# The second layer's bias added by GpSimd, and a power moved between two scatters

### What is the reference?

```python
x1 = layernorm(x)                                    # no weights
agg = epsilon * x1 + einsum('bnm,bmd->bnd', adj, x1)
h = silu(rmsnorm(agg @ W1 + b1, rms_weight))         # 128 -> 512
x = x + h @ W2 + b2                                  # 512 -> 128

y = layernorm(x)
h = rmsnorm(y, ln1_w)
q, k, v = rope(h @ wq.T), rope(h @ wk.T), h @ wv.T   # 4 heads, 2 kv heads, head size 32
y = y + softmax(causal(q @ k.T / sqrt(32))) @ v @ wo.T
flat = rmsnorm(y, ln2_w)
weights = two largest of softmax(flat @ router_w.T), divided by their sum   # 8 experts
out = sum over e of weights[e] * ((silu(flat @ w1[e].T) * (flat @ w3[e].T)) @ w2[e].T)
return x + y + out
```

### What does the change do?

TensorE's two bf16 products and the prologue that built their operands go. The first product of each quarter of the output now opens its part of the bank. GpSimd gets a step `add_b2`, which adds b2 to the group's rows of x once their normalized copy is made; it stands ahead of `rstd_1`. VectorE's addition to x waits for it too. On GpSimd the step `rstd_2` (the power of the inner norm, L450), which stood behind the eight scatters, now stands between the seventh and the eighth.

```diff
--- before.py
+++ after.py
@@ -98,10 +98,6 @@
         before_bf = sb("before_bf", [128, 128], BF16)
         mask_rows = sb("mask_rows", [128, COLS], BF16)
         b1g_sq = sb("b1g_sq", [128, GNN_CHUNKS])
-        b2_left = sb("b2_left", [128, 2, DIM])
-        b2_terms = sb("b2_terms", [128, 2, DIM], BF16)
-        b2_bf = sb("b2_bf", [128, DIM], BF16)
-        sum_terms = sb("sum_terms", [128, 128], BF16)
         gram = sb("gram", [128, DIM])
         gram_b = sb("gram_b", [128, 1])
         ms_base = sb("ms_base", [128, 1])
@@ -413,6 +409,12 @@
                 pool.tensor_tensor(x1_of(d), x1_of(d), x2[:].rearrange("p b c -> p (b c)"), ALU.add
                                    ).then_inc(S("xs_done"), 1)
 
+            def add_b2(a):
+                pool.wait_ge(S("ln1_done"), a + 1)
+                x1 = x1_of(a).rearrange("p (b d) -> p b d", b=PER_GROUP)
+                pool.tensor_tensor(x1, x1, b2g.unsqueeze(1).to_broadcast([128, PER_GROUP, DIM]), ALU.add
+                                   ).then_inc(S("b2_added"), 1)
+
             def rstd_1(z):
                 pool.wait_ge(S("mv1_done"), z + 1)
                 pool.tensor_tensor(var1[:], mv1[:, :, 1], ln_eps[:], ALU.add).then_inc(S("var1_done"), 1)
@@ -486,9 +488,12 @@
                                    rrms2[:].unsqueeze(2).to_broadcast([128, PER_GROUP, EXPERTS]), ALU.mult
                                    ).then_inc(S("exponents_done"), 1)
 
-            def scatter(d):
+            def scatter_most(d):
                 scatter_first(d)
-                scatter_second(d)
+                scatter_choice(d, 1, range(PER_GROUP - 1))
+
+            def scatter_last(d):
+                scatter_choice(d, 1, range(PER_GROUP - 1, PER_GROUP))
 
             def scatter_first(d):
                 pool.wait_ge(S("slot_done"), d + 1)
@@ -500,8 +505,8 @@
             def scatter_second(d):
                 scatter_choice(d, 1)
 
-            def scatter_choice(d, k):
-                for n in range(PER_GROUP):
+            def scatter_choice(d, k, batches=range(PER_GROUP)):
+                for n in batches:
                     pool.indirect_dma_start(t["sorted"][:],
                                             bass.IndirectOffsetOnAxis(ap=slot_of(d)[:, n, k:k + 1], axis=0),
                                             rows_of(d)[:, n, :], None).then_inc(scattered_of(d, n, k), 16)
@@ -516,13 +521,13 @@
                     for late in range(GROUPS - 3, GROUPS):
                         scatter_second(late)
 
-            pipelined(pool, [("D", tokens_step), ("D", sums_out), ("Z", rstd_1), ("A", rrms_1),
-                             ("B", ratio_2), ("Z", add_epsilon), ("B", ln_logits_out), ("D", scatter), ("A", rstd_2),
+            pipelined(pool, [("D", tokens_step), ("D", sums_out), ("A", add_b2), ("Z", rstd_1), ("A", rrms_1),
+                             ("B", ratio_2), ("Z", add_epsilon), ("B", ln_logits_out), ("D", scatter_most), ("A", rstd_2), ("D", scatter_last),
                              ("C", rrms_2)],
 
                       [("D", last_steady_steps), ("D", scatter_first), ("B", ratio_2), ("B", ln_logits_out),
                        ("C", sums_out), ("C", rrms_2), ("C", tokens_step), ("D", last_second)],
-                      first_steps=[("A", rrms_1), ("Z", rstd_1), ("Z", add_epsilon), ("A", rstd_2)],
+                      first_steps=[("A", rrms_1), ("Z", rstd_1), ("A", add_b2), ("Z", add_epsilon), ("A", rstd_2)],
                       once={0: gnn_weights})
 
 
@@ -731,19 +736,6 @@
                 dve.tensor_scalar(ms_base[:], ms_base[:], 1.0 / GNN_HID, RMS_EPS, ALU.mult, ALU.add
                                   ).then_inc(S("prep"), 1)
 
-                dve.wait_ge(gnn_in, 16)
-                terms = [slice(32 * n, 32 * n + 32) for n in range(4)]
-                dve.memset(b2_terms[terms[3], :, :], 0.0)
-                dve.memset(sum_terms[:], 1.0 / 32)
-                for n in range(3):
-                    left = b2g if n == 0 else b2_left[:, n - 1, :]
-                    for two in range(2):
-                        dve.tensor_copy(b2_terms[terms[n], two, :], left[terms[n], :])
-                    if n < 2:
-                        dve.tensor_copy(b2_bf[:], left).then_inc(S("b2_steps"), 1)
-                        dve.wait_ge(S("b2_steps"), 2 * n + 1)
-                        dve.tensor_tensor(b2_left[:, n, :], left, b2_bf[:], ALU.subtract).then_inc(S("b2_steps"), 1)
-                        dve.wait_ge(S("b2_steps"), 2 * n + 2)
                 dve.wait_ge(attention_in, 16)
                 half = HEAD_DIM // 2
                 dve.tensor_scalar(wq, wq, norm1[:, 0:1], HEAD_DIM ** -0.5, ALU.mult, ALU.mult)
@@ -830,6 +822,7 @@
 
                 x1 = x1_of(a, half * COLS // 2, (half + 1) * COLS // 2)
                 dve.wait_ge(S("gnn_psum"), 2 * a + half + 1)
+                dve.wait_ge(S("b2_added"), a + 1)
                 dve.tensor_tensor(x1, pa[half][:, 0:COLS // 2], x1, ALU.add).then_inc(S("x1_done"), 1)
 
             def x1_first(a):
@@ -1217,15 +1210,11 @@
                     pe.matmul(pa[c % 2][:], w1g[:, cols(c)], agg[:], start=True, stop=True).then_inc(S("hid_psum"), 1)
 
             def gnn_out(a):
-                for half in range(2):
-                    pe.wait_ge(S("scaled_done"), 4 * a + 3 + half)
-                    pe.matmul(pa[half][:, 0:COLS // 2], sum_terms[:], b2_terms[:].rearrange("p r d -> p (r d)"),
-                              start=True, stop=False)
                 pe.wait_ge(S("silu_done"), 4 * a + 4)
                 for n in range(PER_GROUP):
                     for c in range(GNN_CHUNKS):
                         last = pe.matmul(pa[n // 2][:, cols(n % 2)], hid[:, c, cols(n)], w2g[:, c, :],
-                                         start=False, stop=(n % 2 == 1 and c == GNN_CHUNKS - 1))
+                                         start=(c == 0), stop=(c == GNN_CHUNKS - 1))
                     if n % 2:
                         last.then_inc(S("gnn_psum"), 1)
 
```

### What does the profiler show before the change?

How to read it: one execution, slowest core, us unless ns; L and a number is a source line. 1 busy time by engine, 2 the same in 40 slices (tenths; PEclk the granted TensorE clock), 3 DMA queues, 4 the chain that set the end, 5 groups by cost and what they waited for, 6 DMA issues and landing times. The chain is left out here.

```text
span 1375.7 us, 43982 instructions
## 1 busy us (share of the span) xinstructions
PE 1307.0 (95%) x11300; PEld 1093.8 (80%) x11301; DVE 942.1 (68%) x3210; ACT 1098.9 (80%) x2987; POOL 1026.9 (75%) x1179
## 2 busy tenths in 40 slices
PE   6999999999999999999997499999999999999996
PEld 4676767677766676767775399999999999999996
DVE  4789999999997999999987344444444444444443
ACT  2799999999997999999997477777777777777774
POOL 3378888888877888888886677777777777777775
PEclk9999999999998999999999699999999999999998
DMA  2712111111111111111211244444444444444443
GB/s 105 246 55 68 53 65 54 64 52 66 50 66 43 67 52 65 54 64 52 66 37 41 81 64 62 62 62 62 62 62 69 72 62 62 62 62 62 62 62 37
DMA packets 124181, 89.88 MB, mean 65 GB/s; under 512 B 17264, under 2 KB 111088, under 8 KB 123888
## 3 DMA queue, kind: packets, MB, share of 16 engines
q0 software_dynamic: 47072, 35.03, 17.9%
q1 hardware_dynamic: 76208, 53.23, 13.2%
q10 hardware_dynamic: 864, 1.19, 0.3%
HBM read 41.75 MB, written 47.64 MB: 65 GB/s over the span
## 5 line engine op out<-in xcount | busy, mean ns | idle before, releaser
L535 POOL DMA_INDIRECT out<-rope_q,token x270 | 420.1, 1556 | 158.2 <-issue 124.5
L696 ACT ACTIVATE hid<-w13e,attention_pack 128x768 f32 x270 | 252.6, 936 | 141.3 <-issue 132.9
L1105 DVE TENSOR_TENSOR probsT<-pb,probsT 128x384 f32<-128x384 f32 x270 | 150.5, 558 | 283.9 <-ACT probsT L711 278.7
L505 POOL DMA_INDIRECT sorted<-rows,slot x240 | 234.2, 976 | 81.8 <-issue 78.9
L1357 PE MATMUL pb<-tokT,hid 128*128 128x128 f32 x1620 | 229.9, 279 | 1.2 <-ACT tokT L703 1.0
L1362 PE MATMUL pb<-tokT,hid 128*128 128x128 f32 x1620 | 226.1, 276 | 0.0
L1357 PEld LDWEIGHTS pb<-tokT,hid 128*128 128x128 f32 x1620 | 203.7, 193 | 6.2 <-issue 2.2
L1362 PEld LDWEIGHTS pb<-tokT,hid 128*128 128x128 f32 x1620 | 203.8, 193 | 0.0
L610 ACT ACTIVATE probs<-pb,neg_max 128x128 f32<-128x128 f32 x512 | 182.3, 406 | 0.4
L711 ACT ACTIVATE probsT<-pb 128x384 f32<-128x384 f32 x270 | 127.1, 471 | 2.2 <-PE pb L1357 2.2
L1227 PEld LDWEIGHTS pa<-gnn_pack,hid 128*128 128x128 f32 x1024 | 116.7, 192 | 14.6 <-ACT hid L580 14.6
(11 more groups left out here) (208 smaller groups left out, 2713.7 us busy)
## 6 DMA issues: line engine op xcount, KB each, us to landing
probs<-sorted SPq DMA_DIRECT2D x270, 66.0 KB, 1.9
xs<-in_x SPq DMA_DIRECT2D x32, 256.0 KB, 2.6
adj_in<-in_adj SPq DMA_DIRECT2D x32, 256.0 KB, 2.8
out<-xs SPq DMA_DIRECT2D x32, 256.0 KB, 2.2
out<-rope_q,token POOLq DMA_INDIRECT x270, 3.3
sorted<-rows,slot POOLq DMA_INDIRECT x240, 2.3
w13e<-in_w13e SPq DMA_DIRECT2D x1, 3072.0 KB, 12.9
out<-zero_rows SPq DMA_DIRECT2D x1, 2048.0 KB, 22.6
```

What stands on the lines that cost most here:

```text
L505: pool.indirect_dma_start(t["sorted"][:], bass.IndirectOffsetOnAxis(ap=slot_of(d)[:, n, k:k + 1], axis=0), rows_of(d)[:, n, :], None).then ...
L535: pool.indirect_dma_start(t["out"][:], bass.IndirectOffsetOnAxis(ap=token[:, u:u + 1], axis=0), expert_out[:, u, :], None, compute_op=ALU. ...
L696: act.activation(w13[:, u % 2, :], w13e[:, bass.ds(expert, 1), :].rearrange("p e n -> p (e n)"), ACT.Copy, scale=norm2[:, 0:1]).then_inc(S ...
L1105: dve.tensor_tensor(hhT[:, u % 2, :], pb[2 + u % 2][:, 0:HID_WIDE], act_g[:, u % 2, :], ALU.mult).then_inc(S("hh_done"), 1)
```

### How long did it take before?

| | |
|---|---|
| time, median of 3 runs | 1374.54 us (1373.41 to 1374.82) |
| the profiled execution | 1377.54 us, its span 1375.7 us |
| TensorE busy, matmuls | 1307.0 us (95%) |
| TensorE busy, weight loads | 1093.8 us (80%) |
| ScalarE busy | 1098.9 us (80%) |
| GpSimd busy | 1026.9 us (75%) |
| VectorE busy | 942.1 us (68%) |
| 300 to 600 us: TensorE matmuls, ScalarE, VectorE, GpSimd busy | 292.10, 274.46, 273.51, 246.93 us |
| granted TensorE clock, 300 to 600 us | 0.98 of full speed |

### What was expected?

The prediction took GpSimd to bound the first stage: a turn of 22.5 + 1.25 + 0.2, about 23.95 us. Over 30 turns 43 us, less some 7 us, gives 1374.5 + 36, about 1411 us, range 1398 to 1424 us.

### What happened to the run time?

Change in run time: +2.4%.

| | before | after |
|---|---|---|
| time, median of 4 runs | 1374.1 us | 1407.13 us (1403.57 to 1409.49) |
| the profiled execution, its span | 1377.54 us, 1375.7 us | 1407.92 us, 1406.1 us |
| 300 to 600 us: TensorE matmuls busy | 292.10 us | 281.90 us |
| 300 to 600 us: ScalarE busy | 274.46 us | 269.66 us |
| 300 to 600 us: VectorE busy | 273.51 us | 275.12 us |

The changed kernel takes 1.0238 times as long (95% interval 1.0215 to 1.0261), 33 us more.

The account below looks back on a forecast made before the run.

Parts of the forecast that it names:

- GpSimd sets the pace: First stage, 32 pipeline turns: GpSimd waits for no other engine in a turn of 22.49 us; TensorE, almost as full, waits.
- TensorE's two bias products are free: Graph layer's output: the products take 0.39 us in a hole before ScalarE's silu, so removing them moves nothing on the path.
- The 1 to 2 us that the prologue on VectorE was to give back: VectorE's prologue for the bias products: removing it gives back perhaps 1 to 2 us, once.
- The addition costs 1.25 us a turn: GpSimd's new 128x512 fp32 addition: 1.27 us long like the one at L413, about 1.25 us from start to start.
- The parted scatters cost 0.2 us more: GpSimd's eighth scatter, now behind the moved power: gap 0.43 instead of 0.30 us, duration 1.05 instead of 0.97 us.
- GpSimd waits for nobody after the change: GpSimd's turn in the first stage: it doesn't wait for VectorE and TensorE, so the turn becomes about 23.95 us.
- The sum: Whole kernel: 30 first-stage turns of 1.45 us, 43 us, less some 7 us, so 36 us more, about 1411 us.
- the 7 us taken off: First stage: some 7 us deducted for the prologue and for few turns where GpSimd waited, as longer turns absorb such waits.
- The way to the other side: First-stage loop through powers, VectorE and TensorE: power 1.26 us earlier, turn 0.2 us shorter, about 1368 us; faster: chance 0.04.

### Why was the prediction right, and where a step failed?

**The main cause.** The first stage goes at the pace of GpSimd, and the change gave GpSimd one more 128x512 addition in each of 32 turns of the software pipeline. With that addition alone, and the power of the inner norm left in its old place, GpSimd's turn went from 22.50 to 23.51 us without a wait for anyone, and the time from 1374.8 to 1404.2 us, against 1407.1 us for the whole change. A second addition whose result nobody reads took it on to 1429.2 us. With the one addition of b2 made by VectorE instead, and awaited in the same place, the time was 1387.0 us. The moved power added 0.16 us a turn, through a wait.

**GpSimd sets the pace.** The forecast read this from a timeline in which a turn of 22.49 us had no wait of GpSimd for another engine. It held for the kernel before and for the addition alone. TensorE was busier by the page (95% of the span against 75%), but GpSimd's busy time leaves out the gaps of about 0.3 us ahead of each scatter, in which it issues.

**TensorE's two bias products are free.** The forecast put them in a hole ahead of the silu. It held: without any b2 the turn stayed at 22.50 us, and TensorE's wait for the silu grew from 0.17 to 0.49 us. The 1 to 2 us that the prologue on VectorE was to give back did not come: the kernel without b2 took 1377.2 us against 1374.8 us, and its first turn was no earlier.

**The addition costs 1.25 us a turn.** Its duration was right, 1.27 us; its price alone was 1.01 us (23.51 less 22.50). The power `ln_rstd`, behind minus_mean, took 1.00 us in place of 1.55 us. Against that the first scatter became longer, 1.53 in place of 1.05 us, and smaller changes make up the rest. This term was too high by about 0.24 us a turn.

**The parted scatters cost 0.2 us more.** This term was mis-sized. The eighth scatter is 1.03 us long in place of 0.96 us, but its gap is 0.19 and not 0.43 us. From the start of the seventh scatter to the first row behind both the eighth and the power it took 3.65 us in the kernel before, and 4.57 us, of which 0.96 us were a wait, with the power moved alone: parting cost GpSimd no work, and what the turn grew by came with the wait. Moved alone, the power costs 0.11 us a turn and nothing that the time shows (1374.9 us against 1374.8 us). On top of the addition it takes 23.67 - 23.51 = 0.16 us a turn; the times, 1404.2 and 1407.1 us, are too near each other for their spreads to confirm it.

**GpSimd waits for nobody after the change.** This step failed. The forecast took the turn as 22.5 + 1.25 + 0.2 = 23.95 us of unbroken work. The measured 23.67 us are 22.76 us of GpSimd's own time and 0.91 us of waiting: at the moved power GpSimd stands until VectorE has written the variance. The row that tells this was in the trace of the kernel before. Its GpSimd timeline (the seventh scatter, then the power) and VectorE's (the variance):

```profile
529.28 0.96 POOL L505 DMA_INDIRECT sorted<-rows,slot  x1 [0.30 <-issue]
...
531.52 1.43 POOL L450 TENSOR_TENSOR rstd<-var,minus_half 128x2 f32<-128x2 f32 x2
```

```profile
530.92 0.15 DVE L859 TENSOR_SCALAR var<-mv 128x2 f32<-128x2 f32 x1
```

The variance is ready at 531.07 us, 0.45 us ahead of the power in its old place but 0.83 us behind the end of the seventh scatter, at 530.24 us.

The wait closes a ring: from the inner norm's power over GpSimd's following steps to the outer power (`rrms_1`, of the first layer's rmsnorm), then over TensorE, ScalarE and VectorE to the next variance. In the changed kernel GpSimd's part, from the start of the inner power to the end of the outer one, takes 10.80 us, since both the eighth scatter and the addition now lie in it, and the way back to the variance 12.78 us. With 0.08 us to the next power that is the turn. In the kernel before the parts were 8.02 and 14.03 us, with 0.45 us to spare. What filled the longer way back there was not separated.

With the addition but without the move the wait was 0. With the addition behind the outer power it was 0 too, and the turn 23.44 us, so the addition's place ahead of the outer power accounts for 0.23 of the 1.17 us, net of what else changed on GpSimd. Its own time is no constant either: it grew by 0.26 us in the changed kernel, though the addition takes 1.24 us from start to start. `ln_rstd` was 0.55 us shorter, minus_mean 0.45 us and the gap ahead of the first scatter 0.27 us, while the outer power was 0.45 us longer.

**The sum.** The forecast was 30 turns of 1.45 us less 7 us, 36 us; measured were 33 us. The turn's growth was forecast too high by 0.28 us, 8 us over 30 turns, and the 7 us taken off (for the prologue and for waits of GpSimd in a few turns, which a longer turn would absorb) nearly cancelled that, so the nearness of 1411 to 1407 us is in part luck. The prologue gave nothing. The absorbed waits differ from one execution to the next: in the profiled execution of the kernel before, two turns in a stretch of lower granted clock (0.86 and 0.93) were 6.6 us longer than two steady ones, in the changed kernel one was 0.5 us longer, and these two executions differ by 30.4 us.

**The way to the other side.** It was that the power's earlier place pays for the addition, with a turn 0.2 us shorter. Moved alone, it gave a turn 0.11 us longer. The power can't start before its variance, and in the kernel before the variance came 0.83 us after the end of the seventh scatter.

### What carries over to other kernels?

Look for the engine that waits for nobody over whole turns, not for the one with the largest busy share: issue gaps don't count as busy, and in this kernel the engine at 75% was the full one. Work that fills another engine's wait is free where it is, and costs time once it is moved to the engine without waits (here 1.01 us a turn for an addition of 1.27 us), so list that engine's turn row by row, start to start, before giving it anything. An operation moved ahead gains nothing when its input is made later than its new place; read the time of its input's last row first, and ask which work now stands between it and whoever waits for what follows.

### What did the runs show of the hardware that was not expected?

In these traces several operations of VectorE with two inputs in SBUF, and several of GpSimd, are longer where they overlap, even when one of them is tiny, and the profile counts the added time as busy. The timeline of VectorE in the changed kernel; L988 and L994 have two inputs of 4 and 8 elements a partition, L901 (kT) two of 512:

```profile
511.90 1.42 DVE L901 TENSOR_TENSOR kT<-rope_k 64x512 f32<-64x512 f32 x2
...
531.69 1.15 DVE L988 SCALAR_TENSOR_TENSOR gate_sums<-gate_sums 128x4 f32<-128x4 f32 x1
...
533.09 0.99 DVE L994 TENSOR_TENSOR rows<-numer,gate_sums 128x8 f32<-128x8 f32 x1
```

L988 starts 0.13 us into GpSimd's addition at L409 (531.56 to 532.83) and ends at 532.84; L994 starts within the new addition at L415 (532.78 to 534.05) and ends at 534.08. In the kernel before the same two rows were 0.16 and 0.17 us long. With the addition behind the outer power L994 was 0.17 us long, while L988, still beside L409, took 1.25 us. It goes the other way too: GpSimd's outer power at L431, 1.01 us long elsewhere, took 1.46 us where it ran beside kT, and the addition put beside kT took 1.81 us. By the Trainium skill, "SBUF — State Buffer", section "Who interferes with whom", an operation of VectorE with two inputs in SBUF contends with one of GpSimd that reads SBUF, because its second input comes through a read interface that the two share, and the shared ports are locked by one of them at a time. The ends at 532.84 and 534.08 us agree with it. When the turn shifts, other operations meet. An addition of 1.24 us from start to start cost 1.01 us as the first and 0.68 us as the second, and the rest is found in operations of GpSimd that became shorter or longer by up to 0.55 us; that each of them is such a meeting was not tested one by one.

An addition of 128x512 in fp32 takes GpSimd 1.27 us and VectorE 0.69 us, 1.84 times as long. The Trainium skill, "GPSIMD Engine Reference", section "Elementwise — side-by-side cycle accounting", has 1.96 for 2048 elements a partition, which is near, for four times as many elements.
